# Normalised rows written by ScalarE, a shorter slot finding and other moments in a planned order of two transformer layers

## The chip, the cores and the metric

One Trainium2 chip, one core of it. The metric is the device time of one launch in microseconds (us). The core has five engines that run their own instruction streams in order and wait for each other on semaphores: TensorE (PE, matmuls and transposes into PSUM), VectorE (DVE), ScalarE (ACT), GpSimd (POOL) and SyncE (SP), which issues most of the transfers (DMA). GpSimd issues the indirect ones.

## The reference, cut to what matters

x has 4 sequences of 512 rows of 128 floats. Both layers have the same form; the first adds a bias, an RMS norm of queries and keys, a gate and a shared expert.

```python
xn = _layernorm(x)
x = x + attention0(xn) + experts0(xn)      # 16 heads of 8; 16 experts, 2 per row, width 64, and a shared one
xn = _layernorm(x)
x = x + attention1(xn) + experts1(xn)      # 16 heads of 8; 8 experts, 2 per row, width 352

def _layernorm(x, axis=-1, eps=1e-05):
    m = jnp.mean(x, axis=axis, keepdims=True)
    v = jnp.var(x, axis=axis, keepdims=True)
    return (x - m) / jnp.sqrt(v + eps)
```

Attention is a full softmax over 512 keys. The router takes a softmax over the experts' logits and keeps the two largest; in layer 1 the two weights are scaled to a sum of 1.

## The kernel before

The work is cut into stages, each of one engine: 8 sequences (A = 0 to 7; 0 to 3 are layer 0, 4 to 7 the same sequences in layer 1), 4 groups of 4 heads in each, so 32 groups, and 4 routes (r = 0 to 3; two sequences and one layer each).

**The order is planned.** `moments` gives every stage a wanted moment, counted in groups (sequence A's group g is at 4A + g). `SETUP[A]` is the moment of the sequence's setup, `ROUTE[r]` that of the routing, `GROUPS[r]` the first moment and step of the route's blocks of experts. `tasks` lists each stage with the time it holds its engine, the time it lasts, and its needs. `engine_orders` goes through them: whenever an engine is free it takes, among the stages whose needs are met, the one wanted earliest, so a later moment means only that other ready work comes first. SLACK is added from engine to engine. The same walk gives matmul results one of 7 PSUM slots. The orders are then written out as fixed instruction streams.

**Setup of a sequence.** LN: VectorE takes mean and variance (lines 1058 to 1063), GpSimd raises variance + eps to the power -0.5 (line 1297). XN: VectorE writes the normalised rows, four instructions (line 1070). XT: TensorE transposes them. Then projections (QV and VG), in layer 0 the norms (SQ, SS, NM), QK, the split of queries and keys into three bf16 parts (HI on ScalarE, PT on VectorE for A = 0 and on GpSimd later), PW (parts to HBM) and RF (parts from HBM into q_stack and k_stack, line 703 and line 708).

**A group.** M: 16 energy matmuls (line 866), whose row maxima VectorE reduces from PSUM (line 1259). MP: GpSimd splits the negated maxima into three bf16 parts. NT: TensorE transposes them (line 875), ScalarE copies them into mxT (line 1007), SP writes them as three rows of q_stack with three transfers (line 715). E: 16 energy matmuls with those rows (line 883), whose exponentials ScalarE writes (line 1015). PV: the products with the values (line 895). AT: transposes and the division.

**A route.** RT and RW: softmax, the two largest, their mask and weights. RK: TensorE counts ranks (into a PSUM slot). SL: VectorE finds the slot of every row (lines 1227 to 1255): `index` for the scattering, `expert` for the weights' loads. SC: 16 indirect transfers by GpSimd scatter xn into blocks of 128 rows of one expert (line 1327). WL and XL load weights and blocks; XG (line 825), GU or GG and UU (lines 832 and 843), GA and DN (line 856) compute four blocks; YS and YG bring results back (line 1338), YC adds them (line 1158). LN of layer 1 needs YC of its sequence.

## Time and profile before

| what | value |
|---|---|
| time, median of 3 runs | 735.85 us (732.88 to 737.26) |
| the profiled execution | 733.13 us |
| its span, first to last instruction | 731.1 us |
| mean granted TensorE clock | 0.912 |

The profile is of one execution. Busy times are sums over an engine's instructions; matmuls are pipelined, so a busy TensorE is not TensorE at its peak. A stretch's granted clock is a share of full speed.

### The profile page before, as it was taken

Reading aid. Unit: us, or ns where it says so; the run is one execution under the profiler, and the core shown is the slowest. Engines: PE = TensorE matmul, PEld = TensorE weight load, DVE = VectorE, ACT = ScalarE, POOL = GpSimd, SP = SyncE. Lnnn points to the kernel's source line nnn. Section 1 sums busy time; section 2 is a strip of 40 time slices with the busy share of each in tenths; the row PEclk is TensorE's granted clock in tenths of the full one; section 3 lists DMA queues with packets and bytes.
Section 4 is the critical chain, followed back from the end, with each engine's and each line's share of the span. In section 5 each row is a group of like instructions: output and inputs, shape, how many; then the busy total and the mean of one; then the engine's idle time right before and its main releaser. Section 6 shows DMA issues by size and latency. Waiting matters only on the chain.

```text
span 731.1 us, 12410 instructions
## 1 busy us (share of the span) xinstructions
PE 639.5 (87%) x3812; PEld 325.2 (44%) x3812; DVE 514.7 (70%) x1127; ACT 436.7 (60%) x811; POOL 303.8 (42%) x406
## 2 busy tenths in 40 slices
PE   3555898999989999889989999979889899999986
PEld 1322243554334554335544654626445465465421
DVE  4899978786758989566766588756567657657632
ACT  2422467876757877456646576646646667667654
POOL 3127861366445526644631224642462022122440
PEclk9877599999989999798979999989998999999987
DMA  8933324454346444256534353354553534432110
GB/s 247 291 126 116 92 82 139 132 170 126 118 137 163 124 125 146 79 156 183 148 107 137 113 168 122 121 167 128 158 173 96 154 94 132 135 113 89 38 44 22
DMA packets 83395, 95.25 MB, mean 130 GB/s; under 512 B 7555, under 2 KB 70531, under 8 KB 83331
## 3 DMA queue, kind: packets, MB, share of 16 engines
q1 hardware_dynamic: 79234, 86.08, 39.4%
q0 software_dynamic: 4096, 8.40, 4.1%
q8 instruction: 31, 0.51, 0.3%
q14 instruction: 34, 0.27, 0.1%
HBM read 67.84 MB, written 26.21 MB: 129 GB/s over the span
## 4 chain that ended last, share of the span: by engine, by line
PE 65%; DVE 15%; issue 5%; DMA 4%; another core or an unknown queue 3%; ACT 3%; SPq 3%; POOL 2%; POOLq 0%; DVEq 0%; ACTq 0%
PE pv_ps L895 14%; PE slot L866 13%; PE slot L883 13%; PE slot L843 10%; PE slot L856 6%; DVE mx L1259 5%; DMA wbuf<-in_experts 2%; PE slot L903 2%; ACT probsT L1015 1%; DVE x L1158 1%; PE slot L832 1%; PE slot L768 1%; PE slot L825 1%; DMA q_stack<-mxT 1%
## 5 line engine op out<-in xcount | busy, mean ns | idle before, releaser
L1259 DVE TENSOR_REDUCE mx<-slot 128x1 f32<-128x512 f32 x512 | 332.9, 684 | 151.2 <-PE slot L866 116.5
L1015 ACT ACTIVATE probsT<-slot 128x512 f32<-128x512 f32 x512 | 283.2, 598 | 106.9 <-PE slot L883 77.4
L866 PE MATMUL slot<-k_stack,q_stack 72*128 72x512 bf16 x512 | 205.8, 409 | 35.9 <-DVE mx L1259 29.1
L883 PE MATMUL slot<-q_stack,k_stack 75*128 75x512 bf16 x512 | 201.1, 408 | 12.1 <-DMA q_stack<-mxT 4.1
L895 PE MATMUL pv_ps<-probsT,v 128*32 128x512 f32 x1024 | 148.2, 652 | 1.1 <-ACT probsT L1015 1.1
L1350 POOL TENSOR_TENSOR hid<-th,up 128x512 f32<-128x512 f32 (+2 forms) x56 | 71.0, 1269 | 144.6 <-DVE th L1122 84.9
L866 PEld LDWEIGHTS slot<-k_stack,q_stack 72*128 72x128 bf16 x512 | 51.0, 101 | 151.6 <-issue 71.9
L883 PEld LDWEIGHTS slot<-q_stack,k_stack 75*128 75x128 bf16 x512 | 51.5, 102 | 77.0 <-issue 36.8
L843 PEld LDWEIGHTS slot<-xgT,wbuf 128*128 128x128 f32 (+1 forms) x576 | 74.6, 187 | 24.3 <-issue 16.2
L1338 POOL DMA_INDIRECT yg<-ys_hbm,index x64 | 61.7, 964 | 53.9 <-issue 36.8
L1327 POOL DMA_INDIRECT xs_hbm<-xn,index x64 | 64.3, 1005 | 41.5 <-DVE index L1249 25.3
L843 PE MATMUL slot<-xgT,wbuf 128*128 128x128 f32 (+1 forms) x576 | 79.4, 282 | 2.3 <-DMA wbuf<-in_experts 2.0
L856 PEld LDWEIGHTS slot<-wbuf,hid 128*128 128x128 f32 (+1 forms) x416 | 51.5, 195 | 9.0 <-issue 6.8
L856 PE MATMUL slot<-wbuf,hid 128*128 128x128 f32 (+1 forms) x416 | 52.7, 279 | 0.2 <-DVE th L1122 0.2
L1357 POOL TENSOR_SCALAR mx_neg<-mx 128x16 f32<-128x16 f32 x32 | 8.8, 276 | 101.3 <-DVE mx L1259 85.6
L895 PEld LDWEIGHTS pv_ps<-probsT,v 128*32 128x32 f32 x1024 | 21.0, 112 | 53.5 <-issue 47.0
L972 ACT ACTIVATE th<-slot 128x512 f32<-128x512 f32 (+1 forms) x40 | 23.8, 596 | 31.7 <-PE slot L843 23.9
L1122 DVE SCALAR_TENSOR_TENSOR th<-th,slot 128x512 f32<-128x512 f32 (+2 forms) x56 | 37.8, 675 | 4.2 <-ACT th L972 4.0
L999 ACT ACTIVATE ys<-slot 128x512 f32<-128x512 f32 x28 | 16.7, 597 | 37.8 <-PE slot L856 37.2
L980 ACT ACTIVATE up<-slot 128x512 f32<-128x512 f32 (+1 forms) x40 | 23.9, 597 | 21.5 <-PE slot L843 17.1
L1019 ACT ACTIVATE pv_sb<-pv_ps 128x512 f32<-128x512 f32 x32 | 19.1, 598 | 21.1 <-PE pv_ps L895 16.6
L1272 DVE RECIPROCAL inv<-slot 128x16 f32<-128x16 f32 x32 | 8.1, 252 | 28.8 <-PE slot L903 26.5
(130 smaller groups left out, 593.7 us busy)
## 6 DMA issues: line engine op xcount, KB each, us to landing
wbuf<-in_experts SPq DMA_DIRECT2D x48, 544.0 KB, 4.3
q_stack<-parts_hbm SPq DMA_DIRECT2D x96, 96.0 KB
k_stack<-parts_hbm SPq DMA_DIRECT2D x96, 96.0 KB
wbuf<-in_experts SPq DMA_DIRECT2D x64, 128.0 KB, 2.2
xg<-xs_hbm SPq DMA_DIRECT2D x28, 256.0 KB, 3.1
ys_hbm<-ys SPq DMA_DIRECT2D x28, 256.0 KB, 4.6
parts_hbm<-parts SPq DMA_DIRECT2D x16, 384.0 KB, 4.4
xs_hbm<-zeros SPq DMA_DIRECT2D x2, 2048.0 KB, 12.7
```

The lines of the kernel that those rows point to most:

```text
L843: last = nc.tensor.matmul(ps[0:rows, b * P:(b + 1) * P], wbuf[1][:, buffer_of(r, 4 * q + b), c0:c0 + rows], xgT[:, q % 2, b * P:(b + 1) * ...
L856: last = nc.tensor.matmul(ps[:, b * D:(b + 1) * D], hid[0:rows, (n0 + c) % HIDS, b * P:(b + 1) * P], wbuf[l][0:rows, buffer_of(r, 4 * q + ...
L866: nc.tensor.matmul(ps[:, 0:N], q_stack[0:STACK, h, j * P:(j + 1) * P], k_stack[0:STACK, h, :], start=True, stop=True).then_inc(slot_full, 1)
L883: nc.tensor.matmul(ps[:, 0:N], k_stack[0:STACK + MAXROWS, h, j * P:(j + 1) * P], q_stack[:, h, :], start=True, stop=True).then_inc(slot_fu ...
L895: last = nc.tensor.matmul(pv_ps[a * 32:(a + 1) * 32, 0:N], v_of(A, j, g * HG + a), probsT[:, k % PROBS, a, :], start=(j == 0), stop=(j == ...
L980: nc.scalar.activation(up[0:rows, n % 2, :], ps[0:rows, 0:N], ACT.Copy, scale=0.5)\
L1015: nc.scalar.activation(probsT[:, k % PROBS, a, :], ps[:, 0:N], ACT.Exp, scale=SCALE).then_inc(slot_free, 1)
L1122: nc.vector.scalar_tensor_tensor(out=th[0:rows, n % 2, :], in0=th[0:rows, n % 2, :], scalar=1.0, in1=slot[plan.ring[source]][0:rows, 0:N], ...
L1259: nc.vector.tensor_reduce(mx[:, g, u // J, u % J:u % J + 1], ps[:, 0:N], AXIS.X, ALU.max)\
L1327: gp.indirect_dma_start(hbm[f"xs{r}"], bass.IndirectOffsetOnAxis(ap=index[r][:, ab, k:k + 1], axis=0), xn[:, (r % 2) * TR + k, :], None).t ...
L1338: gp.indirect_dma_start(yg[:, ab, j, :], None, hbm[f"ys{r}"], bass.IndirectOffsetOnAxis(ap=index[r][:, ab, k:k + 1], axis=0))\
L1350: nc.gpsimd.tensor_tensor(hid[0:rows, n % HIDS, :], th[0:rows, n % 2, :], up[0:rows, n % 2, :], ALU.mult)\
```

## The change

XN moves from VectorE to ScalarE: out = rstd * x + shift, with shift = -mean * rstd, which GpSimd computes in two more instructions behind the power. GpSimd waits for XN of the sequence before, VectorE's LN for the factor of the sequence before. SL reads the ranks in PSUM, uses a scan for the cumulated numbers of blocks instead of a product with a triangle, and finds the expert of each block with one block a partition. The expert weights of a row (the second half of RW and the end of SL) become a stage of their own, SW, wanted 0.822 groups before the route's moment and needing SL. The maxima's three rows go in one transfer. Two loads of triangles go from the start. The moments are others, as are the durations that the planner counts with; SLACK is 0.312; a matmul gets the lowest free slot. The code for slots of two banks' width, which nothing used, is replaced by other unused hooks (MODE, SWITCH, STAY, all empty or zero).

```diff
-SETUP = (-10.64, -0.69, 2.73, 4.24, 9.02, 10.84, 14.41, 18.24)
-ROUTE = (0.51, 5.3, 12.26, 18.16)
-GROUPS = ((3.31, 0.51), (8.11, 0.64), (13.64, 1.12), (19.79, 1.59))
-SLACK = 0.4
+SETUP = (0.034, -0.13, 9.523, 8.512, -0.153, 1.001, -0.11, 34.134)
+ROUTE = (0.673, -2.748, 32.831, 29.364)
+WEIGH = -0.822
+GROUPS = ((8.349, 0.409), (11.533, 0.175), (13.441, 0.299), (19.407, 0.913))
+SLACK = 0.312
...
+        put(t + WEIGH, "SW", r)
...
-        add(dve, ("XN", A), 1.1, 1.25, (pool, ("LN", A)), l and s % 2 == 0 and (pool, ("SC", s // 2, TR - 1)), chain="XN")
+        add(act, ("XN", A), 1.2, 1.35, (pool, ("LN", A)), l and s % 2 == 0 and (pool, ("SC", s // 2, TR - 1)), chain="XN")
...
-                    for a in range(MAXROWS):
-                        sp.dma_start(q_stack[STACK + a:STACK + a + 1, g * HG:(g + 1) * HG, :],
-                                     mxT[a * HG:(a + 1) * HG, g % 2, :]).then_inc(mx_in[g], 16)
+                    sp.dma_start(q_stack[STACK:STACK + MAXROWS, g * HG:(g + 1) * HG, :], mxT[:, g % 2, :])\
+                      .then_inc(mx_in[g], 16)
...
+                if kind == "XN":
+                    A = stage[1]
+                    sc.wait_ge(rstd_done, A + 1)
+                    if A >= B and A % 2 == 0:
+                        sc.wait_ge(scattered[(A - B) // 2], 2 * TR * 16)
+                    for j in range(J):
+                        k = J * seq(A) + j
+                        last = nc.scalar.activation(xn[:, k, :], x[:, k, :], ACT.Identity, scale=rstd[:, j:j + 1],
+                                                    bias=shift[:, j:j + 1])
+                    last.then_inc(xn_done, 1)
...
+                    if A >= 1:
+                        ve.wait_ge(rstd_done, A)
...
+                    ranks = slot[plan.ring["RK", r]][:, 0:(TR + 1) * e].rearrange("p (t e) -> p t e", e=e)
...
-                    link(nc.vector.tensor_tensor(tri_blocks[:, 0:e, 0:e], tri[l][:],
-                                                 n_blocks[:, 0:e].unsqueeze(1).broadcast_to([P, e, e]), ALU.mult))
-                    link(nc.vector.tensor_reduce(first_block[:, 0:e], tri_blocks[:, 0:e, 0:e], AXIS.X, ALU.add))
-                    nc.vector.tensor_tensor(end_block[:, 0:e], first_block[:, 0:e], n_blocks[:, 0:e], ALU.add)
+                    link(nc.vector.tensor_tensor_scan(end_block[:, 0:e], n_blocks[:, 0:e], no_carry[:, 0:e], 0.0,
+                                                      ALU.add, ALU.add))
+                    link(nc.vector.tensor_tensor(first_block[:, 0:e], end_block[:, 0:e], n_blocks[:, 0:e], ALU.subtract))
+                    nc.vector.tensor_scalar(ended[:, 0:e - 1], end_block[:, 0:e - 1], blocks[:], None, ALU.is_le)
...
-                    nc.vector.tensor_reduce(expert_f[0:1, 0:NB[l]], ended[0:1, 0:NB[l], 0:e - 1], AXIS.X, ALU.add)
+                    nc.vector.tensor_reduce(expert_f[:], ended[:, 0:e - 1], AXIS.X, ALU.add)
...
-                    nc.gpsimd.tensor_tensor(rstd[:], var_eps[:], minus_half[:].broadcast_to([P, J]), ALU.pow)\
-                        .then_inc(rstd_done, 1)
+                    if A >= 1:
+                        gp.wait_ge(xn_done, A)
+                    link(nc.gpsimd.tensor_tensor(rstd[:], var_eps[:], minus_half[:].broadcast_to([P, J]), ALU.pow))
+                    link(nc.gpsimd.tensor_tensor(shift[:], mv[:, :, 0], rstd[:], ALU.mult))
+                    nc.gpsimd.tensor_scalar(shift[:], shift[:], -1.0, None, ALU.mult).then_inc(rstd_done, 1)
```

## Rows read from the trace of the kernel before

**Rows 1.** The page's totals: busy us, share of span, instructions.

```profile
PE 639.5 (87%) x3812; PEld 325.2 (44%) x3812; DVE 514.7 (70%) x1127; ACT 436.7 (60%) x811; POOL 303.8 (42%) x406
```

**Rows 2.** Stretches: busy us PE, PEld, DVE, ACT, POOL; granted clock, DMA share, GB/s.

```profile
20.00:40.00 20.00, 9.33 (x38) 6.03 (x37) 18.52 (x48) 7.32 (x11) 4.78 (x4) 0.83 0.99 283
40.00:60.00 20.00, 8.47 (x29) 3.74 (x28) 19.24 (x67) 4.04 (x7) 5.94 (x5) 0.63 0.28 90
60.00:80.00 20.00, 14.80 (x41) 5.93 (x41) 18.99 (x42) 5.79 (x8) 17.05 (x20) 0.67 0.40 128
```

**Rows 3.** The same table for the middle, two parts of it, and the end.

```profile
85.00:700.00 615.00, 574.43 (x3581) 298.58 (x3581) 437.68 (x914) 397.39 (x748) 256.81 (x355) 0.94 0.43 128
300.00:400.00 100.00, 89.92 (x516) 44.77 (x516) 67.10 (x130) 57.66 (x110) 44.40 (x62) 0.86 0.46 136
600.00:700.00 100.00, 97.38 (x636) 49.73 (x636) 67.59 (x113) 66.77 (x129) 25.17 (x42) 0.99 0.33 97
700.00:731.00 31.00, 21.79 (x106) 5.28 (x104) 6.88 (x24) 15.77 (x30) 8.73 (x13) 0.78 0.12 35
```

**Rows 4.** TensorE's waits: for whom, us in total, times, longest.

```profile
PE slot L866 <- DVE mx L1259: 29.1, 18, 6.5
...
PE slot L883 <- DMA q_stack<-mxT: 4.1, 3, 1.9
```

**Rows 5.** TensorE in order of time, the start: start us, us.

```profile
59.24 0.61 PE L866 MATMUL slot<-k_stack,q_stack 72*128 72x512 bf16 x1 [6.46 <-DVE mx L1259]
...
85.57 0.63 PE L883 MATMUL slot<-q_stack,k_stack 75*128 75x512 bf16 x1
```

**Rows 6.** GpSimd in order of time: the power of LN, one small step of MP.

```profile
9.10 1.05 POOL L1297 TENSOR_TENSOR rstd<-var_eps,minus_half 128x4 f32<-128x4 f32 x1 [4.86 <-DVE var_eps L1063]
...
76.75 0.22 POOL L1359 TENSOR_TENSOR mx_rest<-mx_neg,mx_parts 128x16 f32<-128x16 f32 x1
```

**Rows 7.** VectorE in order of time: XN, steps of the first SL, one eviction of sequence 2.

```profile
10.18 1.11 DVE L1070 TENSOR_SCALAR xn<-x,mv,rstd 128x128 f32<-128x128 f32 x4 [1.24 <-POOL rstd L1297]
...
53.38 0.42 DVE L1233 TENSOR_TENSOR tri_blocks<-tri,n_blocks 128x256 f32<-128x256 f32 x1
...
54.29 0.17 DVE L1236 TENSOR_TENSOR end_block<-first_block,n_blocks 128x16 f32<-128x16 f32 x1
...
54.70 0.65 DVE L1240 TENSOR_TENSOR ended<-end_block,blocks 1x480 f32<-1x480 f32 x1
...
65.69 0.41 DVE L1076 TENSOR_TENSOR qk_tok<-slot,bias_tok 128x256 f32<-128x256 f32 x1
```

**Rows 8.** ScalarE's groups by form: busy us, mean ns of one | idle before.

```profile
L939 ACT ACTIVATE qk<-slot,norm_w 128x512 f32<-128x512 f32 x8 | 5.5, 682 | 14.0 <-PE slot L786 14.0
L954 ACT ACT_TABLE_LOAD x4 | 5.1, 1283 | 0.1
...
L942 ACT ACTIVATE qk<-slot 128x512 f32<-128x512 f32 x8 | 4.8, 598 | 1.4 <-PE slot L790 1.4
...
L965 ACT ACTIVATE probs<-rl 128x128 f32<-128x128 f32 x2 | 0.6, 312 | 0.7 <-DVE rl L1192 0.7
```

**Rows 9.** ScalarE in order of time: four exponentials in a row.

```profile
690.12 2.06 ACT L1015 ACTIVATE probsT<-slot 128x512 f32<-128x512 f32 x4 [0.53 <-PE slot L883]
```

**Rows 10.** GpSimd in order of time: the last route's first indirect gathering.

```profile
684.09 1.02 POOL L1338 DMA_INDIRECT yg<-ys_hbm,index  x1 [7.17 <-issue]
```

**Rows 11.** SP's queue in order of time: the first group's maxima.

```profile
78.91 2.02 SPq L715 DMA_DIRECT2D q_stack<-mxT  x3
```

**Rows 12.** TensorE in order of time: sequence 7's transposes, route 3's first block.

```profile
428.51 0.63 PE L763 MATMUL slot<-ident,xn 128*128 128x128 f32 x4
...
502.62 0.60 PE L825 MATMUL slot<-ident,xg 128*128 128x128 f32 x4
```

**Rows 13.** TensorE's groups by line from 500 to 700 us: busy us, mean ns.

```profile
L843 PE MATMUL slot<-xgT,wbuf 128*128 128x128 f32 (+1 forms) x304 | 43.0, 287 | 1.0 <-DMA wbuf<-in_experts 1.0
L856 PE MATMUL slot<-wbuf,hid 128*128 128x128 f32 x168 | 20.2, 276 | 0.0
```

More of the change, by code:

```diff
@@ L343, in tasks @@
             before = (dve, ("YC", r, 0)) if h else (dve, ("YC", r - 1, 1)) if r else None
-            add(pool, ("YG", r, k), 1.92, 4.0, *[(sp, ("YS", r, q)) for q in range(Q[l])], before, chain="YG")
+            add(pool, ("YG", r, k), 2.24, 4.2, *[(sp, ("YS", r, q)) for q in range(Q[l])], before, chain="YG")
         for h in range(2):
-            add(dve, ("YC", r, h), 2.1, 2.2, (pool, ("YG", r, J * h + J - 1)), l == 0 and (dve, ("SD", 2 * half + h)), chain="YC")
+            add(dve, ("YC", r, h), 2.3, 2.42, (pool, ("YG", r, J * h + J - 1)), (dve, ("SW", r)), l == 0 and (dve, ("SD", 2 * half + h)), chain="YC")
     for n, stage in enumerate(gated):
@@ L388, in engine_orders @@
     soon = {engine: [key for key in found if key[0] == engine and not missing[key]] for engine in ENGINES}
-    frees = {freer(stage): stage for engine, stage in found if engine == "PE" and stage[0] in FILLS}
+    frees = {freer(fill): fill for engine, stage in found if engine == "PE" for fill in fills_of(stage)}
     busy = {engine: 0.0 for engine in ENGINES}
@@ L393, in engine_orders, with room, change_of @@
     releases, times = [], []
-    now, left, close = 0.0, len(found), 1e-9
-    def places(kind):
-        width = WIDTH.get(kind, 1)
-        return [k for k in range(0, SLOTS - width + 1, width) if all(vacant[k:k + width])]
-    def choose(kind):
-        free = places(kind)
-        if WIDTH.get(kind, 1) == 1:
-            single = [k for k in free if k ^ 1 >= SLOTS or not vacant[k ^ 1]]
-            free = single or free
-        return free[0]
+    now, left, close, mode = 0.0, len(found), 1e-9, 0
+    def room(stage):
+        fills = fills_of(stage)
+        return not fills or (sum(vacant) >= len(fills) and
+                             held[fills[0][0]] + len(fills) <= AT_ONCE.get(fills[0][0], SLOTS))
+    def change_of(key):
+        return STAY if key[0] == "PE" and MODE.get(key[1][0], 0) != mode else 0.0
     while left:
@@ L417, in engine_orders @@
                 continue
-            could = [key for key in soon[engine] if open_at[key] <= now + close]
-            if engine == "PE":
-                could = [key for key in could if key[1][0] not in FILLS or
-                         held[key[1][0]] < AT_ONCE.get(key[1][0], SLOTS) and places(key[1][0])]
+            could = [key for key in soon[engine] if open_at[key] <= now + close and (engine != "PE" or room(key[1]))]
             if not could:
                 continue
-            key = min(could, key=lambda k: (found[k].wanted, number[k]))
-            task = found[key]
+            key = min(could, key=lambda k: (found[k].wanted + change_of(k), number[k]))
+            task, stage = found[key], key[1]
             soon[engine].remove(key)
-            task.start, task.end = now, now + task.lasts
-            busy[engine] = now + task.holds
+            change = 0.0
+            if engine == "PE":
+                if MODE.get(stage[0], 0) != mode:
+                    change = SWITCH
+                mode = MODE.get(stage[0], 0)
+                for fill in fills_of(stage):
+                    ring[fill] = vacant.index(True)
+                    vacant[ring[fill]] = False
+                    held[fill[0]] += 1
+            task.start, task.end = now, now + change + task.lasts
+            busy[engine] = now + change + task.holds
             times += [busy[engine]]
-            orders[engine].append(key[1])
+            orders[engine].append(stage)
             left -= 1
             moved = True
-            if engine == "PE" and key[1][0] in FILLS:
-                kind, k = key[1][0], choose(key[1][0])
-                ring[key[1]] = k
-                vacant[k:k + WIDTH.get(kind, 1)] = [False] * WIDTH.get(kind, 1)
-                held[kind] += 1
             if key in frees:
@@ L515, in both_layers @@
         steps = sb("steps", [P, TR])
-        blocks = sb("blocks", [1, NB[0]])
-        tri = [sb(f"tri{l}", [P, E[l], E[l]]) for l in range(2)]
+        blocks = sb("blocks", [P, 1])
+        no_carry = sb("no_carry", [P, E[0]])
         x = sb("x", [P, T, D])
@@ L574, in both_layers @@
         w_ab = [sb(f"w_ab{r}", [P, 2, TR]) for r in range(4)]
-        ended = sb("ended", [1, NB[0], E[0] - 1])
-        expert_f = sb("expert_f", [1, NB[0]])
-        expert = [sb(f"expert{r}", [1, NB[r // 2]], I32) for r in range(4)]
+        ended = sb("ended", [P, E[0] - 1])
+        expert_f = sb("expert_f", [P, 1])
+        expert = [sb(f"expert{r}", [P, 1], I32) for r in range(4)]
         wbuf_all = sb("wbuf", [P, WBUF[1] * WROW[1]])
@@ L649, in vacant @@
         def vacant(eng, stage):
-            for old in sorted(plan.earlier[stage]):
-                eng.wait_ge(*emptied(old))
+            if plan.nth[stage]:
+                eng.wait_ge(free[plan.ring[stage]], plan.nth[stage])
         def tiles(A):
```

145 lines of the change are left out of this document (64 added, 81 removed).

## The prediction

> **What bounds the kernel now.** I read the page's totals first. TensorE is busy for 87% of the span, VectorE for 70%, ScalarE for 60% and GpSimd for 42%, so nothing but TensorE is full over the whole run [rows 1]. An average over stages hides the start, so the table by stretches comes next. From 20 to 60 us TensorE works 9.3 and 8.5 us out of each 20 while VectorE works 18.5 and 19.2, and from 60 to 80 us VectorE still has 19.0 [rows 2]. There the bound is VectorE. From 85 to 700 us the picture turns round: TensorE is busy for 574.4 of 615 us and VectorE for 437.7; the last 31 us have TensorE at 21.8 and a granted clock of 0.78 [rows 3]. Within the middle the density varies: 89.9 of 100 us at a clock of 0.86 from 300 to 400 us, 97.4 of 100 at 0.99 from 600 to 700 us [rows 3]. The list of TensorE's waits says who is late: the row maxima on VectorE for 29.1 us, of which one wait of 6.5 us stands in the start, and the transfer of the transposed maxima into q_stack for 4.1 us in three waits [rows 4, 5]. The first energy matmul (line 883) comes at 85.6 us [rows 5]; before it the main loop has not begun in full. So three things can shorten this kernel: a shorter start, fewer of the middle's 40.6 idle us (615 less 574.4), or a higher clock. The profiled execution took 733.1 us (span 731.1 and 2.0 around it), 2.7 below the median of 735.85; the sum below is made against 733.1.
>
> **XN to ScalarE, LN longer on GpSimd.** A sequence's four VectorE instructions take 1.11 us together [rows 7]; eight sequences give 8.9 us off VectorE. GpSimd adds two instructions on 128x4 to the power, which takes 1.05 us today; the nearest row is 0.22 us for a subtraction on 128x16, and such instructions follow each other there with a linking wait [rows 6]. I take 0.3 us each, 0.6 us, between 0.4 and 1.0. ScalarE's four instructions write 128x128 from two per-row operands. The nearest row is 312 ns for 128x128 without any; one per-row operand costs 84 ns in the pair of qk rows (682 against 598); and four 598 ns activations in a row take 2.06 us, an overlap of 0.11 us at each seam [rows 8, 9]. So one takes 312 + 2 x 84 = 480 ns and four 4 x 0.48 - 3 x 0.11 = 1.6 us; without a price for the operands it would be 0.9 us. For the first sequence all this lies on the path, since nothing else can start: +0.6 and +0.5, together **+1.1 us** (from +0.2 to +2). For the second, VectorE in the full stretch of 20 to 80 us gains **-1.1 us** (0 if VectorE was not the end there). For the other six it is hidden: before 85 us ScalarE is busy for 4.0 to 7.3 of 20 us [rows 2], and after it for 397 of 615 [rows 3]. The cover is not free of danger. ScalarE runs in order, XN now waits there for GpSimd's factor, and behind it are queued the evictions of the energy matmuls, for which TensorE waits; before, the row maxima were queued behind the same wait on VectorE. One such wait would cost up to the length of the GpSimd work in front of it, one indirect DMA of about 1 us [rows 10]. On the added waits of LN: GpSimd's waits for XN of the sequence before, VectorE's for the factor, both long done.
>
> The Trainium skill, page "ScalarE: Activation LUTs", section "Rules for kernel authors", speaks against this edit: additions and multiplications belong on VectorE. The row of the trace agrees as far as one sequence goes, 1.11 us on VectorE [rows 7]; by the page's section "What ACT_TABLE_LOAD costs" (186 ns + 0.833 ns a column, 93 ns for each per-row operand, 93 ns of overlap) my estimate from the page for the four is 1.64 us, and the first sequence would come out the same 0.5 us later. By that rule alone eight moves would lose 4 us. The trace speaks against it for the second sequence, where VectorE is the full engine [rows 2].
>
> **Slot finding (SL) and its tail (SW).** Per route of layer 0 the multiplication by a triangle and its reduction go (0.42 us for the first, the second as long), and a copy of the ranks (about 0.3 us, an estimate between the 0.17 and 0.42 rows); a scan and a subtraction stand for one addition (+0.17); the two steps over 480 elements on one row (0.65 us for the first) become short ones near 0.17 [rows 7]. Sum -0.84 - 0.3 + 0.17 - 2 x 0.48 = **-1.9 us** for the first route, inside the stretch in which VectorE is full. The layer-1 forms have under half the elements; I take -0.7 each. The weights move from RW into SW, directly behind SL (its moment is earlier than SL's, but it needs SL); that is neutral in VectorE's time, but the indices are ready earlier and the ranks' latency on TensorE is no longer covered by the weights' instruction. I cost that at nothing where VectorE has a row maximum to do instead, up to 1 us a route where not.
>
> **Maxima rows in one transfer.** Three issues of a group take 2.02 us on the SP queue [rows 11]; one should take a third. 64 of 96 issues go, some 43 us of SP's time. For the group it is 1.35 us sooner, which counts only where the energies wait: 4.1 us in three waits [rows 4], so at most 3 x 1.35. I take **-3 us** (0 to -4). The bytes are the same; no row shows how 12 short rows in one transfer land, and I let them land as the last of the three does today.
>
> **Moments.** Setup of sequence 2 is wanted at 9.52 instead of 2.73, so its VectorE work no longer competes with the first row maxima. Today its four evictions lie between the row maxima from 65.7 us on, two instructions each, 256 columns in 0.41 us [rows 7] and 160 columns: 4 x (0.41 + 0.41 x 160/256) = 2.7 us. I take **-2 us** (0 to -2.7), since the planner still fills gaps with whatever is ready. The experts of layer 0 are wanted from 8.35 instead of 3.31, layer 1's routes at 32.8 and 29.4 instead of 12.3 and 18.2, and sequence 7's setup at 34.1 instead of 18.2. TensorE's work is the same; what changes is how well it is packed. By the middle's own rows: if all 574.4 us ran as densely as 600 to 700 us, the middle would take 590 us (**-25**); if as loosely as 300 to 400 us, 639 us (**+24**). The trace of before can't say which; I take 0 and keep both ends; the other choice of PSUM slot (the lowest free one of seven) lies inside them.
>
> **At the start of the run** two loads go (128 x 320 x 4 bytes, 164 KB). At the 283 GB/s of 20 to 40 us, where the transfer engines are at 0.99 [rows 2], that is 0.6 us; none of TensorE's first work waits for them, so I cost it at nothing (-0.6 to 0).
>
> **Sum.** Start: +1.1 - 1.1 - 1.9 - 2.0 = -3.9. Maxima transfer -3. VectorE in the middle: six XN and three routes, 6 x 1.1 + 1.9 + 2 x 0.7 = 9.9 us less of 437.7, against waits on the row maxima of under 23 us outside the longest; in proportion 0.5, at most 9.9; I take -1. Together -7.9 on 733.1: 725.2, or 727.9 against the median. **Forecast 726 us.**
>
> **Rivals.**
> - *Full TensorE takes it back.* A start that ends sooner only moves TensorE's work forward; matmuls displaced from the start (sequence 2's) must be done where TensorE is full. For it: the middle's 93%. Against: the waits named above are real idle time. The time is then 731 to 738; I put **734**.
> - *Slower: sequence 7's setup is starved.* With the moment 34.1 its transposes yield to every other ready matmul, and the last route hangs on them. Today they start at 428.5 us, the route's first expert block at 502.6 [rows 12], 74.1 us later; its six blocks keep TensorE for about 62 us (288 of 304 matmuls of the first row, 40.8 us, 144 of 168 of the second, 17.3, and six transposes of 0.6) [rows 12, 13]; from the first gathering of results at 684.1 to the end are 47 us [rows 10]. Sum 183. So the transposes may start as late as 731 - 183 = 548 us at no cost; each us beyond that is lost. At 565 to 575 us, where attention of this sequence would be held up too, the price is some 20 us: **747**.
> - *Faster still.* The late moments let experts fill every gap and the middle is as dense as 600 to 700 us: 25 less the part already counted gives **706**.
> - *ScalarE must reload tables for the new function.* Loads at every XN would be 8 x 2; at 1.28 us a load [rows 8] that is 20 us on an engine with a third of its time free: up to +10 us, **735**. Against: the copies of ScalarE stand today among exponentials and tanh, and the lines of copies have no loads.
>
> The Trainium skill, "ScalarE: Activation LUTs", section "Table sets: the hidden batching unit", puts identity into every set, which excludes that rival; no run here shows it yet.
>
> **How the numbers follow.** Forecast (716 to 731) 0.45, taken back 0.20, starved 0.20, faster still 0.12, table loads 0.03. Half a per cent, 3.7 us around 735.85, is about what a measurement of this kernel can tell from no change. Faster: 0.45 + 0.12 = 0.57, and a little of the second case: 0.58. Slower 0.20 and a little of the loads: 0.21. Same: 0.21. The range runs from the densest middle, 706, to the starved case, 747; beyond each I leave 1 in 10.
>
> **What would show it.** The first energy matmul near 81 us instead of 85.6; XN four activations of 1.6 us without a load; one issue of about 0.7 us for the maxima and no TensorE wait on it over 1 us; SL 1.9 us shorter; TensorE's busy time unchanged within its clock. I am wrong if the first energies come later than 85.6 us, if the middle's density leaves the band of 90 to 97%, or if the last route starts after 622 us (548 + 74), when the end hangs on it.

## The result and the profile after

The changed kernel takes 723.14 us in the median (714.41 to 727.21), the kernel before beside it 736.79 us; the ratio is 0.9796, 95% interval 0.9748 to 0.9843. Medians are of all runs, while ratios and intervals leave out, on both sides, the slow runs (over 1.5% above the fastest of their kernel), so a ratio need not be the quotient of its two medians. The profiled execution took 721.43 us (span 719.6, granted clock 0.916; before 733.13, 731.1 and 0.912), 11.7 us less. The forecast was 726, with a range of 706 to 747.

Of the page after, the totals of the engines, as in [rows 1]:

```profile
PE 638.0 (89%) x3812; PEld 321.6 (45%) x3812; DVE 496.6 (69%) x1088; ACT 449.1 (62%) x843; POOL 308.9 (43%) x422
```

TensorE's work is what it was; 10 us of its idle time went (719.6 - 638.0 = 81.6 us, before 731.1 - 639.5 = 91.6). VectorE has 18.1 us less, ScalarE 12.4 us more, GpSimd 5.1 more. Where the idle time went is told by the table of stretches (columns as in [rows 2]), for stretches of [rows 2] and [rows 3]:

```profile
40.00:60.00 20.00, 8.49 (x37) 5.19 (x38) 19.14 (x78) 6.32 (x12) 10.11 (x10) 0.56 0.33 105
60.00:80.00 20.00, 17.21 (x43) 5.32 (x42) 18.16 (x35) 5.00 (x10) 17.58 (x22) 0.67 0.39 131
85.00:700.00 615.00, 577.10 (x3614) 296.96 (x3612) 426.76 (x894) 408.61 (x775) 264.82 (x369) 0.95 0.43 129
...
600.00:700.00 100.00, 94.48 (x610) 47.66 (x609) 60.77 (x107) 63.98 (x123) 32.56 (x52) 0.97 0.29 87
```

From 40 to 60 us nothing changed: VectorE is still full (19.14 of 20) and TensorE works 8.49. From 60 to 80 TensorE has 17.21 instead of 14.80. The middle is denser by a little, 577.10 against 574.43 of 615, and the stretch from 600 to 700 us, the densest before, has lost: 94.48 for 97.38. The gain isn't in one stretch, but most of it comes early. Ahead of 85 us TensorE's idle time fell from 41.8 to 37.5 us, and from 85 to 200 us from 7.3 to 2.9. Of that second stretch, first the kernel before, then the changed one:

```profile
85.00:200.00 115.00, 107.66 (x642) 52.14 (x642) 90.87 (x189) 83.84 (x156) 57.77 (x76) 0.94 0.42 125
85.00:200.00 115.00, 112.12 (x689) 56.89 (x688) 88.01 (x185) 89.72 (x167) 59.46 (x73) 0.95 0.47 142
```

From 200 us to the last group's energies it is 34.6 us before and 32.9 after. TensorE's waits (for whom, us, times, longest), against [rows 4]:

```profile
PE slot L862 <- DVE mx L1259: 16.3, 19, 2.7
PE slot L759 <- ACT xn L932: 15.2, 2, 12.1
...
PE slot L879 <- issue: 6.3, 6, 2.2
```

The row maxima cost the matmuls that they are taken from (line 862) 16.3 us, before 29.1; the longest of line 862 is 2.7, where the start had one of 6.46 [rows 5]. The transfer of the maxima, 4.1 us in three waits before, is no longer in the list; the 6.3 us of line 879 are waits for nothing that the profile shows, and none of the six stands ahead of a group's first energy matmul. Further down the list 4.4 us of the maxima's transposes (line 871), waiting for the same reductions, and 7.0 us on ScalarE's copies (line 899; before 0.8) are larger than before. The steps of the start, in order of time (GpSimd, ScalarE, VectorE, SP's queue, TensorE):

```profile
8.52 1.05 POOL L1299 TENSOR_TENSOR rstd<-var_eps,minus_half 128x4 f32<-128x4 f32 x1 [4.29 <-DVE var_eps L1072]
...
9.94 0.23 POOL L1301 TENSOR_SCALAR shift<-shift 128x4 f32<-128x4 f32 x1
...
10.27 1.65 ACT L932 ACTIVATE xn<-x,shift,rstd 128x128 f32<-128x128 f32 x4 [5.80 <-POOL shift L1301]
...
48.88 0.28 DVE L1219 TENSOR_TENSOR full_blocks<-slot,steps 128x128 f32<-128x128 f32 x1
...
49.51 0.19 DVE L1222 TENSOR_TENSOR_SCAN end_block<-n_blocks,no_carry 128x16 f32<-128x16 f32 x1
...
51.57 0.17 DVE L1236 CAST index<-place_ab 128x16 int32<-128x16 f32 x1
...
76.48 0.86 SPq L711 DMA_DIRECT2D q_stack<-mxT  x1
...
75.24 0.59 PE L871 MATMUL slot<-ident_b,mx_parts 128*12 128x128 bf16 x4
...
79.36 0.63 PE L879 MATMUL slot<-q_stack,k_stack 75*128 75x512 bf16 x1
```

XN is four activations of 1.65 us together on ScalarE, and the factor and the addend take GpSimd from 8.52 to 10.17 us. The finding runs from 48.88 to 51.74, 2.86 us to its indices. The group's maxima need one issue of 0.86 us instead of three of 2.02 [rows 11]. The first energy matmul stands at 79.36 us, before at 85.57 [rows 5]: 6.2 us of the 11.5 us by which the span is shorter. The last group's energies begin at 697.30 instead of 709.40 us, so what lies between gives the other 5.9, and the end behind it nothing (22.3 us, before 21.7).

### The profile page after: what moved, and what is told of

Read it like the earlier page. It is cut to its first block, busy times and chain, and to the rows that moved or that the text cites. A ratio compares the mean times of both kernels' runs of the same rounds, so it can differ in the third digit from the quotient of the medians.

```text
span 719.6 us, 12355 instructions
## 1 busy us (share of the span) xinstructions
PE 638.0 (89%) x3812; PEld 321.6 (45%) x3812; DVE 496.6 (69%) x1088; ACT 449.1 (62%) x843; POOL 308.9 (43%) x422
## 4 chain that ended last, share of the span: by engine, by line
PE 49%; DVE 8%; DMA 5%; issue 3%; POOL 2%; another core or an unknown queue 2%; ACT 1%; SPq 1%; POOLq 0%; DVEq 0%
PE pv_ps L891 11%; PE slot L862 10%; PE slot L879 10%; PE slot L839 9%; PE slot L852 4%; DVE mx L1259 3%; DMA wbuf<-in_experts 2%; PE slot L899 2%; DMA yg<-ys_hbm,index 1%; DVE x L1158 1%; DMA xg<-xs_hbm 1%; POOL yg L1341 1%; PE slot L871 1%; PE slot L821 1%
## 5 line engine op out<-in xcount | busy, mean ns | idle before, releaser
L862 PE MATMUL slot<-k_stack,q_stack 72*128 72x512 bf16 x512 | 206.0, 410 | 18.5 <-DVE mx L1259 16.3
L852 PEld LDWEIGHTS slot<-wbuf,hid 128*128 128x128 f32 (+1 forms) x416 | 50.0, 191 | 8.5 <-issue 5.2
L1013 ACT ACTIVATE mxT<-slot 12x512 bf16<-12x512 bf16 x32 | 18.4, 575 | 18.8 <-PE slot L871 18.8
```

Source lines behind the costliest of these rows:

```text
L852: last = nc.tensor.matmul(ps[:, b * D:(b + 1) * D], hid[0:rows, (n0 + c) % HIDS, b * P:(b + 1) * P], wbuf[l][0:rows, buffer_of(r, 4 * q + ...
L862: nc.tensor.matmul(ps[:, 0:N], q_stack[0:STACK, h, j * P:(j + 1) * P], k_stack[0:STACK, h, :], start=True, stop=True).then_inc(slot_full, 1)
```

## The experiments

Each run has its own runs of the kernel before beside it; ratios are to those. As a second measure, TensorE's idle time in the profiled execution is given (the span less the busy time of the page's first line): 91.6 us in the kernel before, 81.6 in the changed one.

**The parts apart: the order alone, and the code alone.** The first kernel has the changed kernel's planned order and the code of the kernel before; XN goes back into VectorE's order at its planned start. The second has the order of before and all of the new code, with XN moved into ScalarE's order and SW right behind SL.

```diff
+        moved(self.orders, found, "ACT", "DVE", "XN")
...
+        moved(self.orders, found, "DVE", "ACT", "XN")
+        for r in range(4):
+            self.orders["DVE"].insert(self.orders["DVE"].index(("SL", r)) + 1, ("SW", r))
```

> The changed kernel's order (its moments, durations and slots) with the instructions of the kernel before: XN on VectorE, the long SL, three transfers for the maxima; SW does nothing, its work stands in RW and SL again. Theory S (the prediction's sum: the shorter code gives about 6 of the 8 us, by a shorter start, the maxima's transfer and VectorE): 727 to 730 us, ratio to before 0.987 to 0.992, first energies (line 883's matmul) 2 to 4 us later than the 79.4 of the changed kernel. Rival O (the order gives it, the shorter code lies beside other work): 721 to 725 us, ratio 0.979 to 0.984.

> The order of the kernel before with the changed kernel's instructions: each XN taken out of VectorE's order and put into ScalarE's where its planned start falls, SW right behind SL, one transfer for the maxima, the short SL. Theory S: 728 to 731 us, ratio 0.988 to 0.993, first energies at 81 to 83 us instead of 85.6. Rival O: 735 to 739 us, ratio 0.997 to 1.003, with first energies still held to about 85 us by what TensorE has in front of them.

The order alone: 730.81 us, 1.0051 (1.0015 to 1.0088), idle 92.7, first energies at 84.6 us. The code alone: 731.84 us, 1.0015 (0.9971 to 1.006), idle 90.6, first energies at 85.3. Neither gains, and the order alone loses about half a per cent, so no sum of the two gives the 2%: one needs the other. Both expectations for the order alone missed, and so did, for the code alone, the one drawn from the prediction's sum.

**The changed kernel again, and with XN on VectorE** (same factor and addend, same planned order).

```diff
-                        last = nc.scalar.activation(xn[:, k, :], x[:, k, :], ACT.Identity, scale=rstd[:, j:j + 1],
-                                                    bias=shift[:, j:j + 1])
+                        last = nc.vector.tensor_scalar(xn[:, k, :], x[:, k, :], rstd[:, j:j + 1], shift[:, j:j + 1],
+                                                       ALU.mult, ALU.add)
```

> The changed kernel once more, beside the three others on the same chip: 719 to 725 us, ratio 0.976 to 0.984 under either theory. It is the one that the others are read against.

> The changed kernel with XN back on VectorE, in the same form (factor and addend from GpSimd) and at its planned place; every other order is unchanged. Theory S: the first sequence's rows 0.5 us sooner, the second's four instructions back in a full VectorE, six more of 1.1 us among the row maxima: 0 to 3 us slower than the changed kernel, ratio 0.980 to 0.985. A rival (ScalarE's waits for the factor hold up its evictions): 1 to 4 us faster than the changed kernel, ratio 0.975 to 0.979.

Again: 717.75 us, 0.984 (0.9791 to 0.9888), idle 83.0. With XN on VectorE: 716.37, 0.9791 (0.9734 to 0.9847), idle 79.8. In an order that stands, the engine of XN is worth nothing that can be measured in the time. Its first energies do come later, at 82.8 us (79.4 and 79.7 in the two profiles of the changed kernel); that is taken back behind the start.

**The changed kernel less one part each:** the long finding with the weights begun in RW, as before; the maxima in three transfers; the moments and the SLACK of before, planned anew with the new code and SW wanted right behind SL; and SLACK alone at 0.4. Of the first edit's code the diff shows the part that is longest on VectorE.

```diff
-                    link(nc.vector.tensor_tensor_scan(end_block[:, 0:e], n_blocks[:, 0:e], no_carry[:, 0:e], 0.0,
-                                                      ALU.add, ALU.add))
+                    link(nc.vector.tensor_tensor(tri_blocks[:, 0:e, 0:e], tri[l][:],
+                                                 n_blocks[:, 0:e].unsqueeze(1).broadcast_to([P, e, e]), ALU.mult))
+                    link(nc.vector.tensor_reduce(first_block[:, 0:e], tri_blocks[:, 0:e, 0:e], AXIS.X, ALU.add))
...
-                    sp.dma_start(q_stack[STACK:STACK + MAXROWS, g * HG:(g + 1) * HG, :], mxT[:, g % 2, :])
+                    for a in range(MAXROWS):
+                        sp.dma_start(q_stack[STACK + a:STACK + a + 1, g * HG:(g + 1) * HG, :],
+                                     mxT[a * HG:(a + 1) * HG, g % 2, :]).then_inc(mx_in[g], 16)
...
-SETUP = (0.034, -0.13, 9.523, 8.512, -0.153, 1.001, -0.11, 34.134)
+SETUP = (-10.64, -0.69, 2.73, 4.24, 9.02, 10.84, 14.41, 18.24)
...
-SLACK = 0.312
+SLACK = 0.4
```

> The changed kernel, every order as planned there, with the slot finding of the kernel before (long SL, weights begun in RW, the two triangle loads); SW holds the weights' tail. Order alone gave 1.005 and the changed kernel 0.984 beside it, XN's engine made no difference, so 15 us hang on SL or on the maxima's transfer. Theory P (the order fits only the durations it was planned with: SL lasts 6 us where 3 are planned, VectorE is late from the first route on): 727 to 732 us at a before of 730, ratio 0.996 to 1.003, first energies at 82 to 84 us and the third group's 8 us or more later than in the changed kernel. Rival Q (the maxima's transfers): 718 to 721, ratio 0.984 to 0.988. By the prediction's own price (1.9 + 1.9 + 2 x 0.7 us of VectorE): 719 to 723.

> The changed kernel, every order as planned there, with three transfers for the maxima instead of one. Both planners count 0.75 us of SP for this stage; three issues take 2.0 us and one 0.84, with half a us more until it lands. Rival Q (32 x 1.15 us of a SP queue in which every other load stands behind): 727 to 732 us at a before of 730, ratio 0.996 to 1.003. Theory P: 717 to 721, ratio 0.983 to 0.988. The prediction's price (3 us): ratio 0.988.

> The changed kernel's code and planner (with its durations), planned anew with the moments and the SLACK of the kernel before; SW is wanted right behind SL. Theory P (what counts is that plan and code fit): 716 to 723 us at a before of 730, ratio 0.981 to 0.990. A rival, M (the new moments themselves are better): 728 to 733, ratio 0.997 to 1.004.

> The changed kernel planned with SLACK 0.4 instead of 0.312 and nothing else: the orders come out different in places. It shows how much of the time hangs on the accident of one order. Theory P: like the changed kernel, 714 to 723 us, ratio 0.979 to 0.990. If one plan is a lucky draw: anything up to the kernel before, ratio 0.990 to 1.010.

| the changed kernel with | us | ratio to before | 95% interval | TensorE idle, us |
|---|---|---|---|---|
| long finding, weights begun in RW | 725.17 | 0.9979 | 0.9947 to 1.0011 | 90.1 |
| three transfers | 719.39 | 0.9871 | 0.9829 to 0.9913 | 84.8 |
| moments of before, planned anew | 717.62 | 0.9904 | 0.9859 to 0.9948 | 87.7 |
| SLACK 0.4 | 715.19 | 0.9833 | 0.9792 to 0.9875 | 81.2 |

Without the new routing code a gain of 0.2% is left; but that part holds two edits, the length of the finding and the place of the weights, and this run doesn't tell which of them pays. The three transfers and SLACK can't be told from the changed kernel (0.984 and 0.9796). With three transfers, too, TensorE hardly waits for them in this order (0.4 us, in the two waits that the profile puts down to them). With the moments of before and the new code in a fresh plan 1% remains, and the idle time is 5 to 6 us longer; but the interval overlaps that of the changed kernel's second measurement, and each set of moments was tried in one plan.

**The two edits of the routing apart.** The first kernel is the changed one with the weights' first part back at the end of RW; the second has the long finding, but the weights behind it.

```diff
                 elif kind == "RW":
...
+                    link(nc.vector.scalar_tensor_tensor(out=cw[:, :, 0:e], in0=marked[l][:, :, 0:e],
+                                                        scalar=(NOT_THERE + TAKEN) / 2, in1=probs[l][:, :, 0:e],
+                                                        op0=ALU.is_lt, op1=ALU.mult))
+                    if l == 1:
...
                 elif kind == "SW":
...
-                    link(nc.vector.scalar_tensor_tensor(out=cw[:, :, 0:e], in0=marked[l][:, :, 0:e],
```

> The changed kernel's order and its short slot finding; only the weights' first part (the product with the probabilities and, in the second layer, the sum, the reciprocal and the rescaling) stands back in RW, ahead of the rank matmuls. With this and the long finding together the kernel lost 1.5% (0.9979 against 0.98 to 0.984). Theory W (the weights' place carries it): the chain of five in the second layer stands ahead of the row maxima while GpSimd works and is stretched, 3.2 us beside 0.7 behind SL, and so the second layer's routes cost TensorE 3 to 4 us each; the time is 724 to 728 for 731 before, 0.990 to 0.997, and TensorE's wait near the third route is 4 us or more. Theory L (the length of the finding carries it): the weights' place is worth 0.3 us a route, and the time stays at 716 to 720, 0.980 to 0.986.

> The changed kernel's order, with the weights behind the finding as there; the finding alone is the long one (the copy of the ranks, the triangle with its two larger steps, the block ends on one row). In the trace of the kernel that had both long, the first finding took 4.69 us for 2.86, and the second group's energies stood 4.2 us later, the third's 6.2 us. Theory L: the finding carries the 1.5%: 724 to 728, 0.990 to 0.997, and the third group starts its energies 5 to 6 us later than in the changed kernel. Theory W: the finding's 1.9 us in the first route and 1 us in each other come back in the middle as the first route's 6 us did in part, and the time is 716 to 721, 0.980 to 0.987. If each holds a half, both kernels stand near 0.99.

With the weights early: 723.88 us, 0.9903 (0.9866 to 0.994), idle 87.1. With the long finding: 715.7 us, 0.9797 (0.973 to 0.9865), idle 81.0, the same as the changed kernel. So the place of the weights pays, and with the weights late the length of the finding doesn't. The two don't add: with both as before the ratio was 0.9979 (0.9947 to 1.0011), so beside early weights the long finding costs another 0.8%. The kernel with the long finding shows that it is long (VectorE in order of time):

```profile
49.13 0.30 DVE L1225 COPY rank<-slot 128x144 f32<-128x144 f32 x1
...
50.57 0.42 DVE L1233 TENSOR_REDUCE first_block<-tri_blocks 128x16 f32<-128x256 f32 x1
...
51.44 0.65 DVE L1238 TENSOR_TENSOR ended<-end_block,blocks 1x480 f32<-1x480 f32 x1
...
53.65 0.17 DVE L1247 CAST index<-place_ab 128x16 int32<-128x16 f32 x1
```

From 49.13 to 53.82 us, 4.7 us and its larger steps of 0.42 and 0.65, as before; and yet the end comes no later. The third group's energies begin 5.4 us later than in the changed kernel (120.3 for 114.9), those of the fifteenth 0.4 earlier (364.1 for 364.5). Against the changed kernel's second profile the 5.0 us (115.3) have become 2.4 there (361.7): the middle takes back half of the difference or more. Where the weights cost is seen in the last route. The kernel with the weights early, in order of time (VectorE, GpSimd, TensorE):

```profile
440.43 1.19 DVE L1211 TENSOR_SCALAR mask<-marked 128x64 bf16<-128x64 f32 x1
441.54 0.21 DVE L1213 SCALAR_TENSOR_TENSOR cw<-marked,probs 128x64 f32<-128x64 f32 x1
441.79 1.00 DVE L1217 TENSOR_TENSOR prob_sum<-top 128x8 f32<-128x8 f32 x1
...
443.27 0.82 DVE L1220 TENSOR_TENSOR cw<-cw,prob_sum 128x64 f32<-128x64 f32 x1
444.12 2.48 DVE L1259 TENSOR_REDUCE mx<-slot 128x1 f32<-128x512 f32 x4
...
440.41 1.16 POOL L1322 TENSOR_TENSOR parts<-rest,parts 128x512 bf16<-128x512 f32 x1
441.52 1.24 POOL L1320 TENSOR_TENSOR rest<-qk,parts 128x512 f32<-128x512 f32 x1
442.84 1.17 POOL L1321 TENSOR_TENSOR parts<-qk,parts 128x512 bf16<-128x512 f32 x1
...
440.87 0.38 PE L879 MATMUL slot<-q_stack,k_stack 75*128 75x512 bf16 x1
444.87 0.39 PE L862 MATMUL slot<-k_stack,q_stack 72*128 72x512 bf16 x1 [3.61 <-DVE mx L1259]
445.09 1.45 PE L839 MATMUL slot<-xgT,wbuf 128*128 128x128 f32 x8
...
447.19 1.92 PE L839 MATMUL slot<-xgT,wbuf 128*128 128x128 f32 x8
```

And the changed kernel at the same instructions:

```profile
443.46 1.19 DVE L1211 TENSOR_SCALAR mask<-marked 128x64 bf16<-128x64 f32 x1
444.57 2.47 DVE L1259 TENSOR_REDUCE mx<-slot 128x1 f32<-128x512 f32 x4
...
457.39 0.25 DVE L1245 TENSOR_TENSOR prob_sum<-top 128x8 f32<-128x8 f32 x1
...
458.12 0.22 DVE L1248 TENSOR_TENSOR cw<-cw,prob_sum 128x64 f32<-128x64 f32 x1
...
443.91 0.38 PE L879 MATMUL slot<-q_stack,k_stack 75*128 75x512 bf16 x1
445.31 0.39 PE L862 MATMUL slot<-k_stack,q_stack 72*128 72x512 bf16 x1 [1.02 <-DVE mx L1259]
445.53 1.06 PE L839 MATMUL slot<-xgT,wbuf 128*128 128x128 f32 x8
...
446.86 1.05 PE L839 MATMUL slot<-xgT,wbuf 128*128 128x128 f32 x8
```

GpSimd is splitting queries and keys there, one instruction of 1.16 us after the other. VectorE's sum of the two weights, 0.25 us behind the finding, takes 1.00 us and ends at 442.79, when GpSimd's instruction ends (441.52 + 1.24 = 442.76); the rescaling, 0.22 us behind the finding, takes 0.82 and ends at 444.09, GpSimd's next at 444.01. The row maxima stand behind the chain, and TensorE waits 3.61 us for one instead of 1.02. Then comes a second price: the same two sets of eight matmuls of line 839 last 1.45 and 1.92 us instead of 1.06 and 1.05. The table of stretches shows why (columns as in [rows 2]), first the kernel with the weights early, then the changed one:

```profile
440.90:444.90 4.00, 0.39 (x4) 0.04 (x1) 3.83 (x8) 1.38 (x3) 3.84 (x4) 1.00 0.29 84
444.90:449.20 4.30, 4.30 (x21) 3.68 (x22) 2.90 (x5) 1.25 (x3) 1.62 (x2) 0.60 0.89 239
```

```profile
443.90:445.30 1.40, 0.39 (x3) 0.00 (x0) 1.40 (x3) 1.40 (x3) 1.40 (x2) 1.00 0.58 143
445.30:449.10 3.80, 3.79 (x30) 3.45 (x30) 3.80 (x7) 2.18 (x5) 3.64 (x4) 1.00 0.35 82
```

Behind a stretch in which TensorE worked 0.39 of 4.00 us, the granted clock is 0.60 for the next 4.3 us: most of it at the lower level of 1.2 GHz. Behind the shorter wait it stays at 1.00. From 440.87 (3.04 us ahead of the changed kernel's 443.91) to the energies at 449.17 (1.20 behind its 447.97), this place costs 4.2 us: 2.6 of waiting and 1.6 of slower matmuls. The second layer's first route shows the same pattern: GpSimd splits beside the chain, TensorE waits 2.43 us for a row maximum ahead of the rank matmuls, where the changed kernel does not wait, and the granted clock is 0.50 for the next 5.9 us; the place costs 5.0 us (the same products start at 261.61 and 261.84, line 828's next matmuls at 271.59 and 266.83). The order alone and the kernel with both parts as before also have the weights early, and there the last route's wait is 4.76 us; the product with the probabilities is held up too (1.22 us in the latter). Three further profiles in the changed order have the weights late and XN on ScalarE: the second measurement, the three transfers and the long finding. They wait 1.01 to 1.02 us at this place and keep the clock at 1.00 behind it. The profiled spans differ by only 2.4 us, since the kernel with the weights early had got 3 us ahead between the two routes; its ratio is 0.6 to 1.1% above the two of the changed kernel.

**The place of the weights in the kernel before, alone.** The chain stood in the trace of before, too, in order of time on VectorE and TensorE:

```profile
449.86 1.05 DVE L1216 TENSOR_TENSOR prob_sum<-top 128x8 f32<-128x8 f32 x1
...
451.38 0.82 DVE L1219 TENSOR_TENSOR cw<-cw,prob_sum 128x64 f32<-128x64 f32 x1
...
452.99 0.39 PE L866 MATMUL slot<-k_stack,q_stack 72*128 72x512 bf16 x1 [1.55 <-DVE mx L1259]
```

> The kernel before in everything but one: the weights' first part (the product with the probabilities and, in the second layer, the sum, the reciprocal and the rescaling) stands behind the finding, ahead of the weights' tail, in place of standing ahead of the rank matmuls. In the changed kernel's order this place was worth some 5 us (0.9903 with the weights early, 0.98 with them behind). In the trace of the kernel before the chain of five in the last route lasted 449.62 to 452.20, 2.58 us, with three row maxima waiting behind it; behind the finding the same five took 1.15 us in another kernel with this order. Theory W (the place pays in any order): the finding ends 2.5 us earlier in each route of the second layer and 0.25 us in the first, and the time falls by 3 to 5 us: 0.993 to 0.996. Theory F (it pays only where the rest of the order has been planned for it, as with all of the new code in the old order, 1.0015): the finding ends earlier by as much, but a wait that stands later takes it back, and the time is 0.998 to 1.002 of the kernel before.

```diff
                 elif kind == "RW":
...
-                    link(nc.vector.scalar_tensor_tensor(out=cw[:, :, 0:e], in0=marked[l][:, :, 0:e], scalar=taken,
-                                                        in1=p, op0=ALU.is_lt, op1=ALU.mult))
...
                 elif kind == "SL":
...
+                    link(nc.vector.scalar_tensor_tensor(out=cw[:, :, 0:e], in0=marked[l][:, :, 0:e],
+                                                        scalar=(NOT_THERE + TAKEN) / 2, in1=probs[l][:, :, 0:e],
+                                                        op0=ALU.is_lt, op1=ALU.mult))
...
                     link(nc.vector.tensor_tensor(is_b[:, :, 0:e], place[:, :, 0:e],
```

735.62 us beside 738.79: 0.9954 (0.9913 to 0.9995). By the runs this one edit gains about half a per cent without any planning, though the interval almost reaches 1. In its trace, VectorE and TensorE in order of time:

```profile
447.48 1.87 DVE L1259 TENSOR_REDUCE mx<-slot 128x1 f32<-128x512 f32 x3
...
452.91 0.17 DVE L1245 TENSOR_TENSOR prob_sum<-top 128x8 f32<-128x8 f32 x1
...
453.56 0.25 DVE L1248 TENSOR_TENSOR cw<-cw,prob_sum 128x64 f32<-128x64 f32 x1
...
448.96 0.35 PE L818 MATMUL slot<-mask,ones_b 128*128 128x64 bf16 x8
449.17 0.38 PE L866 MATMUL slot<-k_stack,q_stack 72*128 72x512 bf16 x1
```

The row maxima follow the mask at once, the sum takes 0.17 and the rescaling 0.25 us, and TensorE's wait of 1.55 us behind the rank matmuls is gone. From 453 to 457 us the kernel before has a granted clock of 0.74; here it is 1.00 from 449 to 457. The profiled execution as a whole doesn't show the gain: the nineteenth group's energies begin at 449.8 us instead of 453.8, but the last group's at 709.8 instead of 709.4, and the idle time is 91.3 us for 91.6.

**XN on VectorE, planned anew.** The same code as in the earlier run with XN on VectorE, but the plan knows of it.

```diff
-        add(act, ("XN", A), 1.2, 1.35, (pool, ("LN", A)), l and s % 2 == 0 and (pool, ("SC", s // 2, TR - 1)), chain="XN")
+        add(dve, ("XN", A), 1.1, 1.25, (pool, ("LN", A)), l and s % 2 == 0 and (pool, ("SC", s // 2, TR - 1)), chain="XN")
```

> The changed kernel with the normalised rows on VectorE by the same factor and addend, and the order planned anew for that place (VectorE, 1.1 us, in place of ScalarE, 1.2 us); moments, finding and transfer as in the changed kernel. With the order left as it was, VectorE in this place gave 0.9791 beside the changed kernel's 0.984. If the engine of this step is without weight, as that run says, this one stands at 0.978 to 0.986 too, 715 to 720 us; what differs then is only how the order happens to fall. If the planned order had been held back by the step's own place on ScalarE, it stands below 0.977. If ScalarE's place is what lets the planner find the early third group, it stands at 0.988 or above, and the third group starts at 120 us or later (114.9 in the changed kernel).

730.34 us, 0.9994 (0.995 to 1.0038), idle 90.6: all of the gain is lost, with the same code and the same moments. XN is not always as cheap as before: the third sequence's four instructions take 3.89 us (VectorE, and the last of the three GpSimd instructions beside it):

```profile
59.91 3.89 DVE L1070 TENSOR_SCALAR xn<-x,rstd,shift 128x128 f32<-128x128 f32 x4
...
62.57 1.15 POOL L1322 TENSOR_TENSOR parts<-rest,parts 128x512 bf16<-128x512 f32 x1
```

With XN on VectorE in the order that stands, the eight sequences take 1.11 to 2.80 us; on ScalarE, in the changed kernel, 1.63 to 1.65. The third group's energies begin at 128.5 us (114.9 in the changed kernel), and the waits of TensorE between 85 and 350 us name others than XN:

```profile
PE slot L862 <- DVE mx L1259: 6.8, 6, 3.7
PE slot L828 <- DMA wbuf<-in_experts: 5.7, 2, 3.8
PE slot L871 <- POOL mx_parts L1364: 3.9, 1, 3.9
```

Weights that come late (5.7 us) and a split of maxima that comes late (3.9) aren't in the changed kernel's list of that stretch. Another plan from nearly the same durations is 1.6 to 2% slower. Whether it is XN's place, what GpSimd costs it there, or chance in how the plan falls, stays open: the planned durations were not varied otherwise.

## Why the prediction was right, and where it wasn't

The direction and the size held: -7.9 us forecast, -11.7 between the profiled executions, 2.0% by the ratio. Several terms under it did not, and the sum came out near partly by luck: terms without effect stood in it, and effects that were costed at nothing did not.

- **XN.** The first sequence was to lose 1.1 us, +0.6 on GpSimd and +0.5 on ScalarE. GpSimd takes 1.65 us instead of 1.05 [rows 6], ScalarE 1.65 instead of VectorE's 1.11 [rows 7]: 0.60 and 0.54. One instruction takes 483 ns by the groups by form, 480 were worked out. The gain of 1.1 us from a full VectorE for the second sequence can't be told from nothing in the time (0.9791 with XN on VectorE), though the first energies come 3 us later there. VectorE's 1.11 us is also the price beside a quiet GpSimd only; it was up to 2.80 and 3.89 us in the runs. The rule of the Trainium skill, page "ScalarE: Activation LUTs", section "Rules for kernel authors", that additions and multiplications belong on VectorE, agrees with one sequence (1.65 us against 1.11); the time of the whole kernel shows nothing for or against it. No table is loaded for the new function, 10 loads before and after, and that rival falls. The Trainium skill, "ScalarE: Activation LUTs", section "Table sets: the hidden batching unit", by which identity is in every set, agrees.
- **The finding.** -1.9 us for the first route: 4.7 us to 2.86, right as a duration and wrong as a gain. I took it as path, since VectorE is full from 20 to 80 us. The kernel with the long finding, weights late, is as fast; only beside early weights does the length cost 0.8%. There the rival of the full TensorE was right: it takes back what one stage ahead of it saves.
- **The weights' move:** "that is neutral in VectorE's time", and for the ranks' latency "I cost that at nothing where VectorE has a row maximum to do instead". This is the step that failed most. VectorE did have row maxima to do, but before the move they stood behind the chain, and TensorE waited for them. The durations stood in the trace, 1.05 us for a sum of two on 8 columns and 0.82 for the rescaling; I priced the chain as moved work and not as what is queued behind it. By the ratios it is worth 0.5% in the kernel before (an interval that almost reaches 1) and 0.6 to 1.1% in the changed one, beside the moments the largest term that the runs found.
- **Maxima in one transfer.** -3 us (0 to -4). The issue takes 0.86 us, 0.7 was forecast; the three waits are gone. But with three transfers in the changed order TensorE's waits for them are 0.4 us instead of 4.1, so it is mostly the order that removed the waits which this term was taken from. The ratios, 0.9871 with three and 0.984 and 0.9796 with one, allow -3 and also nothing.
- **The moments.** -2 us was put on the evictions of sequence 2 leaving the start. They did not leave: the projections stand at 59 to 64 us on TensorE, before at 63.6 to 68 (line 764 and line 768). On the contrary, sequence 3's transposes came forward, from 93.5 to 64.5 us. By one plan each, the moments are worth 0.6 to 1.1% all the same, by how the rest is packed, the term for which I took 0 with bounds of -25 and +24. Two plans of nearly the same work stand 1.6 to 2% apart in the runs, which is what those bounds were for.
- **VectorE in the middle,** -1: its idle share rose (426.76 us busy for 437.68) and the waits on row maxima fell by 12.8 us over the whole run, of which the longest before, 6.5, stood in the start. Which part of that is due to less work and which to the order was not separated.
- **The sum.** I added terms as if each held by itself. Order alone +0.5%, code alone 0, both -2%; in the changed order weights early cost 0.6 to 1.1%, the long finding nothing, both together 1.4 to 1.8%. In these runs a plan paid only with the durations and places of the code that it was made for. The one rival on the slower side, a starved sequence 7, asked whether its transposes start after 548 us; they start at 431.6, so it was far off. The densest case, 706, fell with the stretch from 600 to 700 us, which got looser; the middle's density of 93.8% (577.1 of 615) is inside the band of 90 to 97%, and the first energies, near 81 us by the forecast, came at 79.36.

Left open: why the code alone, which contains the weights' move, does not show the 0.5% that the move gives by itself; the two intervals overlap (0.9971 to 1.006 and 0.9913 to 0.9995).

## What to carry to other kernels

Ask of a moved step what was queued behind it, and read its duration from the place where it stands: the same 0.2 us instruction can cost 1 us where another engine holds it up, and the engine that waits then can pay again in its clock. In this kernel with its planned order neither the code nor the order had a price of its own; measure an edit in a plan made for it, and make more than one plan before a per cent is put down to the edit. A saving ahead of a full engine may be taken back behind it: with the long finding TensorE's longest wait for a row maximum in the start was 4.4 us instead of 1.7, and the whole was no longer.

## What the runs showed of the hardware

VectorE instructions with two operands in SBUF, and of those with one operand the mask (64 columns) and XN (128 columns), end with the elementwise GpSimd instruction that runs beside them: 440.43 + 1.19 = 441.62 beside 440.41 + 1.16 = 441.57, and the two above; XN's last at 59.91 + 3.89 = 63.80 beside 62.57 + 1.15 = 63.72. Without such a neighbour the mask takes 0.20 us (in the kernel before, at 272.70) and one of XN 0.34. The product with the probabilities, two operands as well, came in between two of GpSimd's (441.54 to 441.75); there GpSimd's took 1.24 us instead of 1.16. The reciprocal and the addition of a constant between them, of 8 columns and one operand each, keep to 0.20 and 0.17 us. ScalarE's XN keeps to 0.48 to 0.50 us an instruction throughout. The Trainium skill, page "SBUF — State Buffer", section "SBUF: two separate sides", says that VectorE and GpSimd share a port pair that one of them holds for a whole instruction, while the other waits. The rows with two operands agree; why the mask and XN belong to them, no run here shows.

A wait of TensorE can cost more than its length. Behind a wait of 3.6 us the granted clock was 0.60 for 4.3 us, behind one of 2.4 it was 0.50 for 5.9 us, and behind one of 1.0 it stayed at 1.00. Within one kernel, too, the time follows the granted clock: over the runs of the kernel before beside the experiments it falls by about 6 us per 0.01 (a straight line through their 91 spans, at clocks of 0.894 to 0.932).
